# Attention kernel: value tiles of a unit in groups of 2, 3 and 3 between the score steps

**Trace summary.** The page is one execution under the profiler, slowest core; times in us unless marked ns, Lnnn a source line. Parts: engine busy times, 40 slices in busy tenths (PEclk is TensorE's granted clock), DMA queues, the critical chain, the costliest instruction groups (busy, mean ns, idle before and its releaser), DMA issues.

```text
span 508.2 us, 6413 instructions
## 1 busy us (share of the span) xinstructions
PE 477.7 (94%) x2299; PEld 289.5 (57%) x2299; DVE 361.6 (71%) x632; ACT 232.8 (46%) x325; POOL 284.9 (56%) x159
## 2 busy tenths in 40 slices
PE   2996799998999999999999999999999999999997
PEld 1685667654455555555565555454555555554587
DVE  3937878577778787776777777878787877765632
ACT  2345763334453645453545454544536353537310
POOL 2704012267495858667775859495959677674000
PEclk9999799999999999999999999999999999999999
DMA  8100014430611101111111112102111011430323
GB/s 267 36 1 1 2 41 181 146 114 2 208 31 45 42 23 43 43 34 42 23 52 23 42 22 55 41 25 52 35 30 42 25 41 43 94 116 1 105 85 105
DMA packets 24005, 29.95 MB, mean 59 GB/s; under 512 B 10467, under 2 KB 17158, under 8 KB 23558
## 3 DMA queue, kind: packets, MB, share of 16 engines
q1 hardware_dynamic: 22822, 25.35, 18.0%
q0 software_dynamic: 1152, 4.19, 2.1%
HBM read 16.49 MB, written 8.65 MB: 49 GB/s over the span
## 4 chain that ended last, share of the span: by engine, by line
PE 65%; DVE 23%; ACT 7%; issue 2%; DMA 1%; SPq 1%; DVEq 0%; ACTq 0%
PE psO L1172 18%; PE psM L1056 12%; PE psS L1142 9%; PE psS L1154 8%; DVE row_max L768 5%; DVE k L759 4%; DVE kk L758 4%; DVE qq L755 4%; ACT prob L624 3%; PE psO L1188 3%; PE psS L1199 2%; PE psS L1095 2%; PE psM L1199 2%; PE psM L1038 1%; PE psM L1008 1%
## 5 line engine op out<-in xcount | busy, mean ns | idle before, releaser
L461 POOL TENSOR_TENSOR acc<-acc,prob 128x1024 f32<-128x1024 f32 x90 | 214.2, 2380 | 56.2 <-ACT prob L624 49.7
L768 DVE TENSOR_REDUCE row_max<-psM 128x1 f32<-128x512 f32 x256 | 169.7, 689 | 68.9 <-PE psM L1056 64.8
L624 ACT ACTIVATE prob<-psS 128x1024 f32<-128x1024 f32 x128 | 130.9, 1025 | 142.4 <-PE psS L1154 142.4
L1172 PE MATMUL psO<-prob,v_raw 128*64 128x512 f32 x512 | 123.8, 605 | 0.0
L1056 PE MATMUL psM<-kk,qq 128*128 128x512 f32 x256 | 100.4, 425 | 3.7 <-DVE row_max L768 0.7
L1142 PE MATMUL psS<-qq,kk 128*128 128x512 f32 x256 | 82.3, 403 | 0.7 <-ACT xnT L608 0.7
L1154 PE MATMUL psS<-qm,k 66*128 66x512 f32 x256 | 80.7, 396 | 0.0
L1056 PEld LDWEIGHTS psM<-kk,qq 128*128 128x128 f32 x256 | 44.5, 187 | 59.7 <-issue 42.9
L1172 PEld LDWEIGHTS psO<-prob,v_raw 128*64 128x64 f32 x512 | 31.1, 136 | 56.6 <-issue 49.8
L461 POOL TENSOR_TENSOR acc<-prob 128x1024 f32<-128x1024 f32 x15 | 35.4, 2360 | 46.3 <-ACT prob L624 46.3
L1142 PEld LDWEIGHTS psS<-qq,kk 128*128 128x128 f32 x256 | 46.7, 189 | 24.9 <-issue 12.2
(11 more groups left out here) (189 smaller groups left out, 541.1 us busy)
## 6 DMA issues: line engine op xcount, KB each, us to landing
qm<-qq SPq DMA_DIRECT2D x16, 256.0 KB, 3.0
v_d<-xnT POOLq DMA_DIRECT2D x8, 512.0 KB, 3.4
v_raw<-v_d SPq DMA_DIRECT2D x16, 256.0 KB, 2.9
wide<-weight_d SPq DMA_DIRECT2D x32, 128.0 KB, 2.9
x_sb<-in_x_dram SPq DMA_DIRECT2D x4, 512.0 KB, 6.6
base_d<-x_sb SPq DMA_DIRECT2D x1, 2048.0 KB, 7.8
wo_raw<-in_L_ffn_Wo_dram SPq DMA_DIRECT2D x2, 512.0 KB, 6.1
base<-base_d SPq DMA_DIRECT2D x1, 1024.0 KB, 8.5
```

Of the source, the lines that this page charges most:

```text
L461: nc.gpsimd.tensor_tensor(acc[:, u % 2, :], *ins, ALU.add).then_inc(sum_done, 1)
L624: act.activation(prob[:, s % NPB, :], psS[:, s % 2, :], ACT.Exp, scale=SCALE).then_inc(exp_done, 1)
L768: dve.reduce_max(row_max[:, m // NH, m % NH:m % NH + 1], unit_half(psM, m % NH), AX.X).then_inc(max_found, 1)
L1172: mm = pe.matmul(unit_half(psO, u % 2)[half * DH:(half + 1) * DH, :], v_raw[u % NS][:, t, :], unit_half(prob[:, (NT * u + t) % NPB, :], ha ...
```

**Timings so far.**

| | before |
|---|---|
| median of 2 runs | 511.18 us (508.57 to 513.78) |
| profiled execution: its time | 509.9 us |
| profiled execution: span | 508.2 us |
| TensorE busy | 477.7 us (94%) |
| VectorE busy | 361.6 us (71%) |
| ScalarE busy | 232.8 us (46%) |
| GpSimd busy | 284.9 us (56%) |
| chain that ended last, by engine | PE 65%; DVE 23%; ACT 7% |
| mean granted TensorE clock | 0.993 of full speed |

**Reference program.**

```python
x = x + xattn(layernorm(x), ctx, ctx)   # 2 x 1024 queries, 64 keys each
x = x + ffn(layernorm(x))

def ffn(x):                             # x: 2 x 1024 x 256, H = 8 heads, DH = 64
    s = sigmoid(x @ Ws)                 # a gate for each head, only the top 3 kept
    q, k, v = heads(x @ Wq), heads(x @ Wkv)
    attn = softmax(q * DH ** -0.5 @ k.T)        # 1024 x 1024 for each batch row and head
    proj = (attn @ v) @ Wo + bo
    return sum over heads of proj * scores      # scores: the kept gates
```

**Patch.**

`pv_tile` is called for three groups of tiles in a unit, no longer four: tiles 6 and 7 of the unit before in step 1, tiles 0, 1 and 2 in step 4, tiles 3, 4 and 5 in step 7. The groups after steps 3 and 5 are gone. The 16 half tiles for the maxima lie differently in steps 3 to 6: the numbers by step were 1, 3, 3, 2, 3, 2, 2, 0 and are 1, 3, 3, 3, 2, 3, 1, 0. VectorE runs `weigh` behind maximum 11 (counted from 0), which was 8.

```diff
--- before.py
+++ after.py
@@ -875,7 +875,7 @@
                         add_bias((0, 3, 6, 8, 11, 13, 14).index(m))
                     if m == 3 and u > 1:
                         keep_o_lo(u - 2)
-                    if m == 8 and u:
+                    if m == 11 and u:
                         weigh(u - 1)
                 split_max(u + 1)
                 if u == 0:
@@ -1202,7 +1202,9 @@
                                 mm.then_inc(proj_done, 1)
 
 
-            GAPS = ((0, 0, 1), (0, 1, 2), (2, 0, 1), (0, 1, 1), (2, 0, 1), (0, 1, 1), (2, 0, 0), (0, 0, 0))
+            GAPS = ((0, 0, 1), (0, 1, 2), (2, 0, 1), (2, 0, 1), (0, 1, 1), (2, 0, 1), (1, 0, 0), (0, 0, 0))
+
+            VALUES = {1: (-2, -1), 4: (0, 1, 2), 7: (3, 4, 5)}
             for u in range(U):
                 halves = iter(range(NH * NT))
 
@@ -1237,14 +1239,13 @@
                         pe.wait_ge(max_kept, U)
                         pe.wait_ge(o_done, U - 2)
                         project_out(0, range(H - 1))
-                    if t % 2:
-                        if t == 1 and u:
-                            pv_tile(u - 1, NT - 2)
-                            pv_tile(u - 1, NT - 1)
-                            denominators(u - 1)
-                        if t > 1:
-                            pv_tile(u, t - 3)
-                            pv_tile(u, t - 2)
+                    for v in VALUES.get(t, ()):
+                        if v >= 0:
+                            pv_tile(u, v)
+                        elif u:
+                            pv_tile(u - 1, NT + v)
+                    if t == 1 and u:
+                        denominators(u - 1)
             pv_tile(U - 1, NT - 2)
             pv_tile(U - 1, NT - 1)
             pe.wait_ge(o_done, U - 1)
```

**Outcome.** Run time went up by 3.4%.

| | before | after |
|---|---|---|
| median | 512.31 us (10 runs, 508.57 to 516.96) | 530.23 us (11 runs, 525.16 to 535.17) |
| ratio to before | | 1.0344, 95% interval 1.0288 to 1.0400 |
| span of the profiled execution | 508.2 us | 532.7 us |
| DVE busy | 361.6 us | 376.4 us |
| POOL busy | 284.9 us | 285.3 us |

The change makes the kernel slower by 3.4%. The profiled execution of after had a lower granted clock ahead of its first negation of maxima, before any changed code runs (a mean of 0.87 of full speed against 0.97; from there on 1.00 in both), so the steady units and the stretch from that negation to the end are compared here, and not the spans: 8.7 of the 12.3 us that PE is busy longer lie ahead of it too. The mean of a unit is taken over twelve distances from one negation to the next.

A forecast was written before the change was run, and what follows sets the result against it. TensorE was taken as the bound, except where VectorE's maxima hold it up. Per unit -0.2 + 1.1 - 0.35 gave about +0.55 us, some +8 us over 14 units, shaded to +5.5: 516.5 us, 509 to 521 in 8 cases of 10.

The forecast's parts named there:

- What counts is switches and stalls: Whole unit: TensorE bounds it except where VectorE's maxima hold it up; no arithmetic is removed, so only these two matter.
- One value group fewer saves 0.2 us of switching a unit: TensorE, each unit: two half tiles right behind a value group take 0.67 us against 2 x 0.23 for plain ones.
- Stalls of 0.8 us where three half tiles for the maxima stand in a row, and of 0.3 us where two do: Steps 2 and 3, then 5 and 6: TensorE waits for VectorE's maxima, 0.69 us each, with only two psM halves.
- The three-tile group at the boundary of two units pushes TensorE back by 0.9 us: Unit boundary: TensorE comes 0.9 us later against VectorE's chain, which hides about 0.35 us of earlier stall.
- Sum without the wait: Per unit: -0.2 + 1.1 - 0.35, about +0.55 us; the forecast had no term for a wait on GpSimd.
- shaded from +8 to +5.5 us: Total over 14 middle units, lowered because exposed weight loads, 0.27 us each, may partly hide.
- The later weights have slack: Weights, 1.00 us and some 2.5 us later now, still reach the scaling roughly in time; a slip there has slack.

**Why the prediction was wrong.**

The main cause of the slowdown is a wait between VectorE and GpSimd that the prediction did not see. VectorE negates the eight maxima of each partition with a `tensor_scalar`, an operation of 0.17 us, and it ends only when the addition that GpSimd has in hand ends. Before the change 0.56 us of that addition was left (the negation took 0.59 us), after it 1.74 us (1.76 us). TensorE's transpose of the maxima waits for it. With GpSimd's fifth addition held back until the negation was done, and nothing else altered, the changed kernel took 516.8 us in place of 530.2: 13.4 of the 17.9 us (by the ratios to the kernel before, 1.0344 and 1.0091, 2.5 of the 3.4%). With the negation written as a reduction, and the low part of the maxima behind it replaced by a reciprocal, it took 515.1 us. The other way round, the kernel before took 540.7 us in place of 511.6 when its fifth addition was held back until just ahead of the negation.

The prediction was 516.5 us with 509 to 521, and the kernel without the wait took 516.8 us; that does not save it, since the change as it stands brings the wait with it. Step by step:

- "What counts is switches and stalls": this step failed. The prediction counted the time of TensorE's matmuls and of VectorE's reductions and had no term for the lengths of VectorE's small instructions, as if they could not change. The negation stood in the timeline before with 0.59 us while a similar small one beside it took 0.17, and one in the first unit took 1.72 us. I did not ask what sets that length, nor where GpSimd's additions would lie once a group of three value tiles came ahead of step 5's scores and exponential. In its place the runs showed 0.94 us more a unit from this wait (25.28 against 24.34 us with GpSimd held, means of twelve units).
- One value group fewer saves 0.2 us of switching a unit: too small. The 0.2 us are what the two half tiles behind a group take longer (0.66 us and not 2 x 0.23). But the group itself has a fixed part too: two tiles take 1.87 us and three 2.73, so the third adds 0.86 and some 0.15 us goes with each group. Together that is about 0.35 us. With the wait gone, from the end of the fourth half tile to the start of the projection TensorE took 15.34 us against 15.40 before; a tile of 0.86 us had left this stretch and about 1.15 us of stall had come in, which leaves 0.35 us saved. It was not measured alone.
- Stalls of 0.8 us where three half tiles for the maxima stand in a row, and of 0.3 us where two do: right in size. The three lost 0.9 us, the pair of steps 5 and 6 took 0.72 us instead of 0.47. The reason was too narrow: with the row of three taken apart, a unit gained only 0.28 us, since eight half tiles within twenty matmuls stalled at two other places for 0.6 us.
- The three-tile group at the boundary of two units pushes TensorE back by 0.9 us, of which 0.35 falls on time that was stall before: right. With the wait gone, from the start of the projection to the end of the fourth half tile of the next unit TensorE took 8.99 us against 8.49, so 0.50 of the 0.86 us remained.
- Sum without the wait: forecast +0.55 us a unit, measured +0.42 in the units read here (-0.35 + 1.15 - 0.36 comes to 0.44) and +0.38 in the mean of twelve.
- The total was then shaded from +8 to +5.5 us, because loads of weights might partly hide. Measured with GpSimd held was +5.2 us (516.8 against 511.6, ratio 1.0091, interval 1.0047 to 1.0134). That it is so near is partly luck. The stalls did not shrink; what made the sum smaller was the larger saving for a group, and the first unit became 1.25 us shorter, which the forecast left out. From the first negation to the end, a stretch that the profiles show at the full clock, the difference is 3.7 us (413.4 against 409.8).
- The later weights have slack: right. With GpSimd held, the scaling waited about 0.6 us for its weights and the chain of waits did not pass through it.

The same wait worked the other way once. In the kernel before, the negation at 121.72 us, in the first unit, took 1.72 us; in after, the one at 128.21 us took 0.17. The distance from it to the next negation was 1.38 us shorter after the change. (The distance ahead of it was 1.25 us shorter too, but that one ends where the negation starts, so it belongs to the regrouping.) The change moved the negations of fourteen units to the bad phase and one to the good.

To the last link, why a `tensor_scalar` waits and a reduction does not: the runs show only that it is so. The Trainium skill, page "SBUF — State Buffer", section "SBUF: two separate sides", says "The shared pair is an exclusive lock, not a bandwidth split": of a GpSimd operation and a VectorE operation that is in a two-port mode or has two inputs in SBUF, whichever starts first has the port pair for its whole instruction. The trace agrees in that the negation, which started second, ended with the addition, at 280.04 against 280.02 us. The Trainium skill, page "VectorE: DVE Perf Modes", section "The perf-mode tier table", lists `tensor_scalar` on fp32 in SBUF with a 2x mode and `tensor_reduce` with 1x only; the two runs agree, 0.17 us for the reduction and 1.76 for the `tensor_scalar`, both beside a running addition. That the `tensor_scalar` ran in that mode is not shown.

**What to carry to other kernels.**

When a small VectorE instruction takes several times what its size asks for, lay GpSimd's timeline beside it before anything else is costed: if the ends coincide, its length depends on when it starts against that operation, and any change of order can change it. Where such an instruction lies on the path of TensorE, write it in a form that does not wait (here a negated reduction, with the low part behind it replaced by a reciprocal: 515.1 us) or start GpSimd's long operation behind it (516.8 us); here either took back 13 to 15 us of 18. A count of matmuls and reductions can be right to half a microsecond a unit and still miss the result, if an engine off the critical path was assumed to be independent.

**What the runs showed of the hardware that was not expected.**

- VectorE's `tensor_scalar` on 8 numbers a partition took 0.17 us with GpSimd idle, and 0.59, 1.76 and 2.23 us with 0.56, 1.74 and 2.20 us of a GpSimd addition left. It ended 0.02 to 0.03 us after the addition each time. The longest comes from the kernel before with GpSimd's fifth addition held back until the last maximum was found: there a unit took 25.58 us in place of 23.96.
- The weights' `tensor_tensor` with both inputs in SBUF (64 x 16) took 1.02 us beside an addition, and 0.17 us at 511.93 us of after, where GpSimd had none left; `reciprocal` (0.20 to 0.23 us) and `tensor_reduce` (0.17 us) went through beside one.
- The wait can change its size without any change of either instruction: holding back one addition a unit was worth 13.4 us, and TensorE waited for GpSimd because of it only once, for 0.35 us.
